# Small experts' gather: products over 32 tokens in four row groups, rows written in runs of four values

**Trace summary.** The page is one execution under the profiler, slowest core; times in us unless marked ns, Lnnn a source line. Parts: engine busy times, 40 slices in busy tenths (PEclk is TensorE's granted clock), DMA queues, the critical chain, the costliest instruction groups (busy, mean ns, idle before and its releaser), DMA issues. The chain is left out here.

```text
span 3353.8 us, 47416 instructions
## 1 busy us (share of the span) xinstructions
PE 2915.7 (87%) x16200; PEld 2411.1 (72%) x16200; DVE 1791.1 (53%) x3204; ACT 904.7 (27%) x1507; POOL 838.2 (25%) x945
## 2 busy tenths in 40 slices
PE   6999866679989976499999999999999999999930
PEld 5777634568875643489889788798897887988920
DVE  4555478746663746654544534545545345355339
ACT  2333227663332222121222212212222122122100
POOL 1111025410002321413223223232242222232125
PEclk9999897789998878799999999999999999999965
DMA  4000001331111115222322312323213223132145
GB/s 155 2 3 3 1 10 31 50 54 26 25 28 34 56 58 200 75 75 44 80 59 49 89 35 59 87 35 79 66 43 94 42 48 98 24 83 57 17 128 188
DMA packets 288149, 200.40 MB, mean 60 GB/s; under 512 B 154624, under 2 KB 222064, under 8 KB 287984
## 3 DMA queue, kind: packets, MB, share of 16 engines
q1 hardware_dynamic: 260592, 145.92, 15.4%
q0 software_dynamic: 21760, 41.97, 7.3%
q10 hardware_dynamic: 5632, 10.28, 0.9%
HBM read 143.04 MB, written 55.05 MB: 59 GB/s over the span
## 5 line engine op out<-in xcount | busy, mean ns | idle before, releaser
L1768 PE MATMUL e_p_h<-e_rows_h,e_w_h 128*128 128x384 f32 (+1 forms) x1536 | 545.5, 355 | 27.9 <-DVE e_rows_l L1682 27.9
L1692 DVE CAST e_hid_h<-e_hid 128x384 fp32r<-128x384 f32 (+1 forms) x384 | 149.3, 389 | 761.7 <-PE e_p_y L1787 560.7
L1770 PE MATMUL e_p_h<-e_rows_h,e_w_l 128*128 128x384 f32 (+1 forms) x1536 | 545.5, 355 | 0.0
L1769 PE MATMUL e_p_h<-e_rows_l,e_w_h 128*128 128x384 f32 (+1 forms) x1536 | 544.2, 354 | 0.0
L1785 PE MATMUL e_p_y<-e_w_h,e_hid_h 128*128 128x512 f32 x1280 | 503.3, 393 | 22.3 <-DVE e_hid_l L1694 22.1
L1787 PE MATMUL e_p_y<-e_w_h,e_hid_l 128*128 128x512 f32 x1280 | 505.6, 395 | 0.0
L1786 PE MATMUL e_p_y<-e_w_l,e_hid_h 128*128 128x512 f32 x1280 | 505.4, 395 | 0.0
L1566 POOL TENSOR_TENSOR e_pool_gap<-ones 128x1 f32<-128x1 f32 x184 | 49.0, 268 | 1237.9 <-DVE e_y L1710 829.4
L1571 POOL DMA_INDIRECT e_got<-normed_rows,e_index x320 | 321.4, 1004 | 89.9 <-issue 85.9
L1768 PEld LDWEIGHTS e_p_h<-e_rows_h,e_w_h 128*128 128x128 f32 x1536 | 289.5, 188 | 60.4 <-issue 28.7
L1769 PEld LDWEIGHTS e_p_h<-e_rows_l,e_w_h 128*128 128x128 f32 x1536 | 289.1, 188 | 31.2
(11 more groups left out here) (301 smaller groups left out, 4408.2 us busy)
## 6 DMA issues: line engine op xcount, KB each, us to landing
e_w_raw<-in_L_ffn_fc_w SPq DMA_DIRECT2D x512, 64.0 KB, 1.9
e_w_raw<-in_L_ffn_fc_w SPq DMA_DIRECT2D x128, 256.0 KB
x_resident<-in_x SPq DMA_DIRECT2D x8, 1024.0 KB
f_w<-in_L_ffn_W SPq DMA_DIRECT2D x32, 256.0 KB, 3.4
s_w<-in_L_ffn_W SPq DMA_DIRECT2D x32, 256.0 KB, 3.8
x_rows<-x_resident SPq DMA_DIRECT2D x8, 1024.0 KB, 4.3
normed_rows<-r_xn SPq DMA_DIRECT2D x8, 1024.0 KB, 4.4
sum_rows<-r_xn SPq DMA_DIRECT2D x8, 1024.0 KB, 6.6
```

The costliest lines, as they stand in the source:

```text
L1692: nc.vector.tensor_copy(hid_h[:, bank, 0:w], hid[:, 0:w]).then_inc(s_hh, 1)
L1768: mm(o, hi, rows_h[:, b, cols], start=b == 0, stop=False)
L1769: mm(o, hi, rows_l[:, b, cols], start=False, stop=False)
L1770: last = mm(o, lo, rows_h[:, b, cols], start=False, stop=b == DC - 1)
```

**Old kernel.**

- median of 3 executions: 3354.23 us (3342.21 to 3356.31)
- profiled execution: 3355.86 us
- its span: 3353.8 us
- granted TensorE clock, mean: 0.93
- TensorE busy: 2915.7 us (87%)
- VectorE busy: 1791.1 us (53%)
- ScalarE busy: 904.7 us (27%)
- GpSimd busy: 838.2 us (25%)
- first and last start of a gather product: 507.6 and 687.8 us

**Task.**

```python
grouped = x.reshape(b, s // g, g, d)                    # g = 32 tokens, d = 512
logits = jnp.einsum('bntd,des->bntes', grouped, Wc) + bc + tie
perm = (logits == jnp.max(logits, axis=-3, keepdims=True)).astype(x.dtype)
permuted = jnp.einsum('bntd,bntes->bnesd', grouped, perm)          # the gather
inner = jax.nn.relu(jnp.einsum('bnesd,esdf->bnesf', permuted, W1) + b1)   # f = 32
result_permuted = jnp.einsum('bnesf,esdf->bnesd', inner, W2) + b2
result = jnp.einsum('bnesd,bntes->bntd', result_permuted, perm)
...
x = x + jnp.tanh(g_ffn[0]) * _L0_ffn_ref(_layernorm(x, axis=-1), ...)
```

**Change tried.** The gather multiplies over the 32 tokens of one group instead of 128: four products per tile, each on its own quarter of the array's rows (32 partitions), each into its own bank, fp32 on both sides, so no picks are spread and no high and low parts are made. A bank collects one of the four groups of each of four tiles, with a stride of four values in the product's output. Two sets of four banks take turns. ScalarE copies banks 0 and 1 of a set, VectorE banks 2 and 3, and a copy writes runs of four neighbouring values of `rows`; the groups in `rows` stand in another order, which the later stage reads by `group_at`. The loop over the chunks is written out, four normalised batches are kept instead of two, the first four of the next chunk are made beside the products, each set of products has its own bank, and the ReLU is done in eight parts.

```diff
-            k.pick = first.enter_context(nc.sbuf_tensor("pick", [P, NT, ES], BF16))
+            k.pick = first.enter_context(nc.sbuf_tensor("pick", [P, NT, ES], F32))
...
+def group_at(t, g):
+
+    return GPT * TPB * (t // TPB) + TPB * g + t % TPB
...
-    QUADS, BANKS, SB = ES // 4, 4, 5
-    by_pool = lambda t: t % 3 < 2
+    QUADS, BANKS, NX = ES // 4, GPT, 4
...
-        p_a = ps("p_a", [P, BANKS, 512])
-        p_w = ps("p_w", [P, 2, 512])
+        p_a = ps("p_a", [P, 2 * BANKS, 512])
...
-        def spread_picks(eng, c, t):
-
-            eng.wait_ge(s_g, NT * c + (t - SB + 1 if t >= SB else 0))
-            (nc.gpsimd if by_pool(t) else nc.vector).tensor_tensor(
-                spread[:, t % SB], k.pick[:, t, :].unsqueeze(1).broadcast_to([P, GPT, ES]),
-                own[:].unsqueeze(2).broadcast_to([P, GPT, ES]), ALU.mult).then_inc(s_spread[by_pool(t)], 1)
...
+        def gathered(eng, c, b, q):
+
+            eng.wait_ge(s_g[q], B * c + b + 1)
+            at = group_at(TPB * b, q)
+            return rows[:, :, at:at + TPB], p_a[:, BANKS * (b % 2) + q, :].rearrange("p (e t) -> p e t", t=TPB)
...
-            with act.Fori(0, DC) as c:
...
-                    nc.scalar.activation(rows[:, :, GPT * t:GPT * (t + 1)].rearrange("p e g -> p g e"),
-                                         p_a[:, t % BANKS, :].rearrange("p (g e) -> p g e", g=GPT), ACT.Copy).then_inc(s_ge, 1)
-            act.wait_ge(s_w1e, SETS * DC)
-            nc.scalar.activation(k.inner[:], k.inner[:], ACT.Relu).then_inc(s_relu, 1)
+            for c in range(DC):
+                if c:
+                    act.wait_ge(s_w1, SETS * c)
+                for b in range(B):
+                    for q in (0, 1):
+                        to, src = gathered(act, c, b, q)
+                        nc.scalar.activation(to, src, ACT.Copy).then_inc(s_ge[q], 1)
+            for j in range(SETS):
+                act.wait_ge(s_w1e, SETS * (DC - 1) + j + 1)
+                part = k.inner[:, QPS * j:QPS * (j + 1), :]
+                nc.scalar.activation(part, part, ACT.Relu).then_inc(s_relu, 1)
...
+            for c in range(DC):
+                if c:
+                    v.wait_ge(s_w1, SETS * c)
                 for b in range(B):
-                    if b + 1 < B:
-                        normalise(c, b + 1)
-                    low(c, b)
-                    for t in range(TPB * b, TPB * b + TPB):
-                        if not by_pool(t):
-                            spread_picks(v, c, t)
+                    for q in (2, 3):
+                        to, src = gathered(v, c, b, q)
+                        nc.vector.tensor_copy(to, src).then_inc(s_ge[q], 1)
+                    if b + NX < B:
+                        normalise(c, b + NX)
+                if c == 0:
+                    v.wait_ge(s_in, 1)
                 for j in range(SETS):
+                    if c + 1 < DC and j < NX:
+                        normalise(c + 1, j)
                     v.wait_ge(s_w1, SETS * c + j + 1)
...
-                    nc.vector.tensor_tensor(part, part, p_w[:, j % 2, :], ALU.add).then_inc(s_w1e, 1)
+                    nc.vector.tensor_tensor(part, part, p_a[:, j, :], ALU.add).then_inc(s_w1e, 1)
...
-                    picks = spread[:, t % SB].rearrange("p g e -> p (g e)")
-                    mm(p_a[:, t % BANKS, :], xn_h[:, b % 2, n, :], picks, start=True, stop=False)
-                    mm(p_a[:, t % BANKS, :], xn_l[:, b % 2, n, :], picks, start=False, stop=True).then_inc(s_g, 1)
-                pe.wait_ge(s_ge, NT * c + NT)
+            for c in range(DC):
+                for b in range(B):
+                    pe.wait_ge(s_xn, B * c + b + 1)
+                    if b >= 2:
+                        for q in range(BANKS):
+                            pe.wait_ge(s_ge[q], B * c + b - 1)
+                    elif c:
+                        pe.wait_ge(s_w1e, SETS * (c - 1) + BANKS * (b + 1))
+                    for t in range(TPB):
+                        for q in range(BANKS):
+                            r = slice(GRP * q, GRP * q + GRP)
+                            last = mm(p_a[:, BANKS * (b % 2) + q, :].rearrange("p (e t) -> p e t", t=TPB)[:, :, t],
+                                      xn[r, b % NX, t, :], k.pick[r, TPB * b + t, :], start=True, stop=True)
+                            if t == TPB - 1:
+                                last.then_inc(s_g[q], 1)
+                for q in range(BANKS):
+                    pe.wait_ge(s_ge[q], B * c + B)
...
-                        last = nc.tensor.transpose(p_a[:, t % 2, g * P:(g + 1) * P], rows[:, :, GPT * t + g], k.ident[:])
+                        last = nc.tensor.transpose(p_a[:, t % 2, g * P:(g + 1) * P], rows[:, :, group_at(t, g)], k.ident[:])
```

More of the change, by code:

```diff
@@ L619, in groups_inner @@
         w = sb("w", [P, WB, NPS, F])
-        xn, spread = sb("xn", [P, 2, TPB, P]), sb("spread", [P, SB, GPT, ES], F32R)
-        xn_h, xn_l = sb("xn_h", [P, 2, TPB, P], F32R), sb("xn_l", [P, 2, TPB, P], F32R)
-        own = sb("own", [P, GPT])
+        xn = sb("xn", [P, NX, TPB, P])
         b1_n, b1 = sb("b1_n", [QUADS, P]), sb("b1", [P, QUADS])
-        p_a = ps("p_a", [P, BANKS, 512])
-        p_w = ps("p_w", [P, 2, 512])
+        p_a = ps("p_a", [P, 2 * BANKS, 512])
         s_b, s_b1t, s_b1, s_in, s_w = sem("bias"), sem("b1_t"), sem("b1"), sem("inner"), [sem("w%d" % n) for n in range(WB)]
[L628 to L631, removed]
+        s_xn, s_w1, s_w1e, s_relu = sem("xn"), sem("first"), sem("first_added"), sem("relu")
+        s_g, s_ge = [sem("gathered_%d" % q) for q in range(BANKS)], [sem("gathered_copied_%d" % q) for q in range(BANKS)]
         block = cx.enter_context(nc.Block())
@@ L636, in _ @@
             sp.dma_start(b1_n[:], a["L0_ffn_b1"].rearrange("(a q) f -> a (q f)", q=4)).then_inc(s_b, 16)
-            with sp.Fori(0, DC) as c:
+            for c in range(DC):
                 for j in range(SETS):
-                    sp.wait_ge(s_w1, SETS * c + (j - WB + 1 if j >= WB else 0))
-                    sp.dma_start(w[:, j % WB], a["L0_ffn_W1"][NPS * j:NPS * (j + 1), bass.ds(c * P, P), :]
+                    if SETS * c + j >= WB:
+                        sp.wait_ge(s_w1, SETS * c + j - WB + 1)
+                    sp.dma_start(w[:, j % WB], a["L0_ffn_W1"][NPS * j:NPS * (j + 1), c * P:(c + 1) * P, :]
                                  .rearrange("e p f -> p e f")).then_inc(s_w[j % WB], 16)
-        def spread_picks(eng, c, t):
-            eng.wait_ge(s_g, NT * c + (t - SB + 1 if t >= SB else 0))
-            (nc.gpsimd if by_pool(t) else nc.vector).tensor_tensor(
-                spread[:, t % SB], k.pick[:, t, :].unsqueeze(1).broadcast_to([P, GPT, ES]),
-                own[:].unsqueeze(2).broadcast_to([P, GPT, ES]), ALU.mult).then_inc(s_spread[by_pool(t)], 1)
[L650 to L663, removed]
+        def gathered(eng, c, b, q):
+            eng.wait_ge(s_g[q], B * c + b + 1)
+            at = group_at(TPB * b, q)
+            return rows[:, :, at:at + TPB], p_a[:, BANKS * (b % 2) + q, :].rearrange("p (e t) -> p e t", t=TPB)
         @block.scalar
@@ L686, in _, with normalise @@
         @block.vector
         def _(v):
+            def normalise(c, b):
+                if B * c + b >= NX:
+                    for q in range(BANKS):
+                        v.wait_ge(s_g[q], B * c + b - NX + 1)
+                for t in range(TPB):
+                    tile = TPB * b + t
+                    last = nc.vector.tensor_scalar(xn[:, b % NX, t, :], k.x[:, tile, c * P:(c + 1) * P], k.mean[:, tile:tile + 1],
+                                                   k.rstd[:, tile:tile + 1], ALU.subtract, ALU.mult)
+                last.then_inc(s_xn, 1)
@@ L688, in _ @@
+            normalise(0, 0)
             v.wait_ge(s_b1, 1)
             nc.vector.tensor_copy(k.inner[:], b1[:].unsqueeze(2).broadcast_to([P, QUADS, N])).then_inc(s_in, 1)
[L690 to L706, removed]
-                for b in range(B):
-                    if b + 1 < B:
-                        normalise(c, b + 1)
-                    low(c, b)
-                    for t in range(TPB * b, TPB * b + TPB):
-                        if not by_pool(t):
-                            spread_picks(v, c, t)
+            for b in range(1, NX):
+                normalise(0, b)
@@ L715, in _ @@
                     v.wait_ge(s_w1, SETS * c + j + 1)
                     part = k.inner[:, QPS * j:QPS * (j + 1), :].rearrange("p a n -> p (a n)")
-                    nc.vector.tensor_tensor(part, part, p_w[:, j % 2, :], ALU.add).then_inc(s_w1e, 1)
-            v.wait_ge(s_relu, 1)
+                    nc.vector.tensor_tensor(part, part, p_a[:, j, :], ALU.add).then_inc(s_w1e, 1)
+                v.wait_ge(s_w1e, SETS * (c + 1))
+            v.wait_ge(s_relu, SETS)
         @block.tensor
@@ L725, in _ @@
             pe.wait_ge(s_b1, 1)
[L726 to L733, removed]
-                    picks = spread[:, t % SB].rearrange("p g e -> p (g e)")
```

(14 more changed lines are left out.)

**Forecast.** VectorE was to bound the gather at about 17.5 us; with products at 13.7, a chunk takes 31.2 instead of 48.4 us, four times saving 69. With half of 4 us more: 3283 us, range 3252 to 3328.

**After the run.** Faster: a run takes 2.8% less time than it did.

The changed kernel takes 3261.53 us (median of 4, 3255.88 to 3264.88) against 3354.18 us before: ratio 0.9724, 95% interval 0.9703 to 0.9745, 92.7 us less. The profiled executions are 90.6 us apart, 3263.2 against 3353.8 us.

A forecast was written before the change was run, and what follows sets the result against it.

The forecast's parts named there:

- The brake of the kernel before: Old gather: no engine full, ScalarE nearest at 32.3 of 35.8 us, from 32 strided evictions of 1099 ns, 35.2 us per chunk.
- VectorE sets the new gather: New gather: VectorE's 16 evictions and 16 normalisations, 11.1 + 5.4 = 16.5 us, set it at about 17.5 us.
- Evictions in runs of four at the unstrided price: Gather's evictions: 597 ns on ScalarE and 692 ns on VectorE, instead of 1099 ns strided.
- Row groups side by side: Gather's products on TensorE: row groups overlap, 256 half products at 37 ns each take 9.47 us.
- alternative of 3335 us: Gather's row groups merely do not overlap, 118 ns per half product; kernel about 3335 us; no chance of its own given.
- slower outcome near 3410 us: No overlap, 190 ns per half product with load: gather 49 us, chunk 63, kernel about 3410; slower in all 0.05.
- the products' stretch: Experts' products after each chunk's gather: they stay near 13.7 us.
- The ends: Shorter start without masks to build and a ReLU in parts: some 4 us, half counted because of longer code.

**Why the prediction came out right, and where it was off.**

**The main cause.** The kernel went from 3354.2 to 3261.5 us because the four gathers went from 139.7 to 68.5 us: each took 34.6 to 35.2 us and takes 16.2 to 16.4 now, the first one 19.6. The change took two brakes away that stood at nearly the same height: ScalarE's strided evictions, and GpSimd's spreading of picks beside VectorE. The next part is a restart of TensorE between the chunks, 3.65 us where it was read, which is gone in three places (11.0 us). Products over 32 tokens are what makes the spreading unnecessary.

**The brake of the kernel before: half of it seen.** The prediction named ScalarE's evictions as what came nearest to holding the gather, since ScalarE was busy in 32.3 of its 35.8 us. (It added them up to 35.2 us, 32 times 1099 ns; each begins before the last has ended, and together they are 29.8 us.) TensorE's weight loads did stand idle for 50.1 us behind them. But with the evictions of the kernel before written in runs of four, and nothing else changed, each took 599 ns instead of 1099, ScalarE's work fell by 48 us, the gathers only by 9.2 in all and the kernel by 13 (3342.9 us). TensorE then waited 55 us for VectorE's low parts and spread picks. VectorE, busy in 29.3 of 35.8 us, looked like second, but its instructions were long because they stood still: 563, 921 and 1009 ns for the normalising, the low parts and the spreading, and 342, 689 and 686 ns once GpSimd was quiet. With GpSimd's spreading left out of that kernel with runs of four, the last product of the stage came at 646.2 us instead of 688.3, 42.1 earlier, and leaving out VectorE's spreading as well gave only 0.9 more. GpSimd's work put back beside the changed kernel, where nothing waits for it, cost 20.4 us and stretched VectorE's normalising from 339 to 514 ns.

The 42.1 us hold only with cheap evictions. No run left GpSimd's spreading out of the kernel before as it was; ScalarE was busy in 31.9 of the 34.6 to 35.2 us of a gather there, so an estimate from this is a gain of at most some 3 us a gather, 12 in all. The forecast did not depend on reading only half of this, since the new gather was built from single instructions: the median of 336 ns for a normalisation, which was the undisturbed time, and not the mean.

**VectorE sets the new gather: right, and nearly to size.** Forecast were 17.5 us; the trace shows 16.4 (531.04 to 547.43 us) and 16.2 and 16.3 in the two later chunks. The first gather took 19.6 us, as VectorE also filled `inner` with the bias there (2.29 us) and had only its first batch ready; it was busy in 19.2 of 19.4 us. VectorE's instructions follow each other 0.60 and 0.26 us apart, less than their 0.69 and 0.34 us, since each begins before the last has ended. A batch with two copies and four normalisations is 2.22 us. With the next chunk's first normalisations, 4.2 us of VectorE's work, not made ahead, the kernel took 3271.9 us, and each of the first three chunks was 3.1 to 4.0 us longer.

**Evictions in runs of four at the unstrided price: right.** 597 ns on ScalarE and 682 ns on VectorE. Written as single values 512 bytes apart they took 1054 and 1020 ns, and the kernel 3278.0 us.

**Row groups side by side: right.** A half product took 33 to 37 ns at the upper clock level (2.14 us for 64, 1.17 us for 32), against 37 ns forecast. With the four row groups one after another it took 72 ns at a granted clock of 1.00 and 120 ns at 0.56, and the kernel 3291.6 us; most of these 30 us came in the two gathers that ran at 0.50 and 0.56. The prediction's alternative of 3335 us for groups that do not overlap was 43 us too slow, since it took its 118 ns from products over the full height; its slower outcome near 3410 us needed 190 ns and did not come. The Trainium skill says in "TensorEngine Tiling (Array Packing)", Key Properties, that different tiles can load weights and multiply in parallel. The runs agree, 33 against 72 ns.

**The term that was mis-sized: the products' stretch.** The prediction kept the experts' products of a chunk at 13.7 us. In the 14.2 us read for it the last products ended at about 554.2 us; then TensorE stood idle for 3.65 us until the next chunk's rows were normalised and split. The changed kernel makes these rows beside the products, so the new stretch is 11.3 us (547.43 to 558.69) and the next gather follows at once. The prediction read a restart as part of the products, although the change removes it. The first chunk took 30.1 us and the later ones 27.2 to 27.7, instead of the 31.2 forecast. From first gather product to last experts' product the stage went from 194.7 to 112.3 us, 82.4 less, where 69 were forecast: 71.2 in the gathers, forecast at 67, and 11.0 in the rest, forecast at 2.

**The ends: too small, and partly for another reason.** The prediction saw 4 us and counted 2 of them, as longer code may cost something when it is fetched. They were 8.2. The first product started 6.6 us earlier, and not because no masks are built: GpSimd had them ready at 498.8 us, and the first product waited until 507.6. There VectorE first filled `inner` with the bias (500.4 to 503.2 us), and then came the normalising and the high and low parts. The change normalises the first batch ahead of that filling, from 498.8 us on, and has no high and low parts. The part behind the last product lost 1.6 us. That the longer code (1.88 instead of 1.77 MB) costs anything is not seen in these times. 82.4 + 6.6 + 1.6 = 90.6 us, the difference of the two spans. The forecast of 71 us less gave 3283 us; the median is 21.5 us under it, inside the range of 3252 to 3328. Gathers, products and ends each gave more than forecast, so none made up for another.

**How the 89.0 us of the stage divide when the brakes are taken away in this order.** The last product moved from 702.3 to 613.3 us. Of this, 14.0 are the runs of four, measured alone in the kernel before; 4.8 of them lie in the experts' products, at a higher granted clock. GpSimd's spreading is 42.1 and VectorE's 0.9. From the kernel with nothing spread (645.3 us) to the change it is 32.0 us: rows made ahead account for 11.6 (last product 624.9 us without them) and an earlier first product for 7.6 (508.6 to 501.0; 1.1 us of this is in the 11.6 too). The remaining 12.8 to 13.9 us fit the evictions' division between two engines, the high and low parts that are gone, and the products over 32 tokens themselves; no run took these apart. Each of these shares moves the limit of the others, so another order gives other shares.

**What to carry to other kernels.**

Where an engine seems busy but its instructions have a mean far above their median, ask what stands beside it: here GpSimd's elementwise work held up VectorE's, and leaving it out gave 42.1 us once the evictions were cheap. Where two engines are nearly full, taking away the load of one alone gives little, and its worth is only seen after the other's is gone. Before a stretch's length goes into a sum, take out the idle time at its end; a restart is often exactly what a change removes. Write an eviction in runs of four fp32 values rather than one by one, and order products over 32 rows so that neighbours use different row groups. In a row they cost little at the upper clock (19.4 instead of 16.3 us a gather) and much near the lower one (31.7 and 34.7 us).

**What was not expected of the hardware.**

- GpSimd's `tensor_tensor` of 128 x 512 (1043 ns) stretches VectorE's `tensor_scalar` of 128 x 128 on SBUF from 339 to 514 ns in the mean and 1161 ns at the most. In the kernel before, VectorE's products and differences of two SBUF tensors took 1009 and 921 ns in the mean, and 686 and 689 ns where GpSimd was quiet. Beside GpSimd's work VectorE's copies out of PSUM kept 680 ns, and so did its additions of one SBUF and one PSUM tensor: in the kernel before with runs of four, those that started at 587.75 and 588.62 us, inside GpSimd's 4.03 us from 585.77 us on, took 0.69 us each. The Trainium skill, "SBUF — State Buffer", Who interferes with whom, says that VectorE contends with GpSimd in its two-port modes, which `tensor_scalar` can enter, and with two SBUF inputs where GpSimd's instruction reads SBUF, for the whole instruction, and not with at most one SBUF input outside those modes. The traces agree on each of the four kinds; in which mode VectorE's `tensor_scalar` ran they do not show.
- A write that steps 512 bytes for each fp32 value nearly doubles ScalarE's copy (597 to 1054 and 1099 ns) and lengthens VectorE's by half (682 to 1020 ns). Reading PSUM with a stride of 128 values cost ScalarE nothing (599 ns). The Trainium skill, "SBUF — State Buffer", Door 1: The DMA port swizzle, says that SBUF's lines are 16 bytes and that each step to a new line is paid for; the writes agree, since runs of four fp32 values, 16 bytes, took the unstrided 597 and 682 ns.
- Products that write their bank with a stride of four values came nearly as fast as the experts' products that write side by side: 1.17 against 1.08 us for 32 half products at the upper clock.
- With the clock at 0.68 in the first gather of the change, a batch of 32 half products took 2.09 us instead of 1.17, and was still under VectorE's 2.22 us. The lower clock costs little where TensorE has such slack. With the row groups in a row there was none, and a gather took 31.7 to 34.7 us at 0.50 to 0.56 and 19.4 us at 1.00.
